# Attention's maxima further ahead of its scores, and the last down products moved in among them

### Which function is being tuned?

```python
def layer1(x):                                   # x: 2048 x 256
    xn = layernorm(x)
    # attention: 16 heads of 16, causal
    q = heads(xn @ W_q.T)
    c = xn @ W_dkv.T                             # latent of 64
    k, v = heads(c @ W_uk.T), heads(c @ W_uv.T)
    p = softmax(where(causal, q @ k.T, -inf) / 4)
    attn = (p @ v) @ W_o_w.T + W_o_b
    # feed-forward, 704 wide (padded to 768)
    g = (xn @ gate_w.T) * gate_s
    u = (xn @ up_w.T) * up_s
    down = ((silu(g) * u) @ down_w.T) * down_s
    return x + attn + down
```

### What does the change do?

LEADS goes from 8 to 16 for each query block. The step "into3" is taken out of the plan; its waits are put to the first later instructions of each engine that need them (the first "cx" of ScalarE, the first "ct" of VectorE, the first "fb" of TensorE). On SyncE the same wait, ahead of the load of the fourth pair's stacks, now asks for the last "v" step instead of the last "d1". The buffer ones_row moves ahead of wd1 in the allocation. The last block's two "d1" steps of two row tiles each become four "dn" steps of one row tile, which use one of the three banks of the maxima, with four additions "da" on VectorE: two stand among the first pair's scores, two at the second and fourth batch of value products.

```diff
-LEADS = (8, 8, 8, 8)
+LEADS = (16, 16, 16, 16)
 LAG = 3
+DOWN_AT = (2, 4)
+RING = ("mx", "mt", "ct", "fa", "fb", "dn")
...
-        plan += [("d1", b, 0)]
-        plan += nxt["xT"] + [("d1", b, 1)] + nxt["xT'"]
+        if b < NB - 1:
+            plan += [("d1", b, 0)] + nxt["xT"] + [("d1", b, 1)] + nxt["xT'"]
...
                 batch += 1
+                plan.append(("at", batch))
...
     for s in plan2:
-        if s == ("d1", b, 1):
-            plan.append(first[0])
         plan.append(s)
...
-    return stage1_plan() + plan + [("into3",)] + loads[EARLY:] + first[1:] + plan3
+    return stage1_plan() + plan + beside_downs(first, loads[EARLY:] + plan3)
+
+
+def beside_downs(first, plan):
...
+    b = NB - 1
+    downs = [("dn", b, i) for i in range(TPB)]
+    mixed, due, users = first[:2] + [downs.pop(0)] + first[2:] + [downs.pop(0)], [], 0
+    mixed += [("da", b, i) for i in range(2)]
+    for s in plan:
+        if s[0] == "at":
+            if s[1] in DOWN_AT:
+                s = downs.pop(0)
+                due.append((users + 3, ("da", *s[1:])))
+            else:
+                continue
+        if s[0] in RING:
+            mixed += [t for n, t in due if n <= users]
+            due = [(n, t) for n, t in due if n > users]
+            users += 1
+        mixed.append(s)
+    return mixed
...
+        ones_row = sb("ones_row", [HEADS, P], F32, s2)
         wd1 = sb("wd1", [P, 2, M1, D], F32R, s2)
-        ones_row = sb("ones_row", [HEADS, P], F32, s2)
...
         def stage2_over(eng):
-            for name, kinds in (("nat_done", "d1"), ("nat_free", "d1"), ("col_lo", "k"), ("T2_hi", "xT"), ("T2_lo", "xT"),
+            for name, kinds in (("nat_done", "v"), ("nat_free", "v"), ("col_lo", "k"), ("T2_hi", "xT"), ("T2_lo", "xT"),
...
-                elif kind == "into3":
-                    stage2_over(pe)
-                    wait(pe, "w2p_lo", ("w2p", 7))
...
+                elif kind == "dn":
+                    _, b, i = step
+                    wait(pe, "h2_lo", ("f1", b, M1 - 1))
+                    wait_bank(pe, step)
+                    product(pe, bank_of(step)[:, 0:D], lambda a, m: hT2[:, a, m, tiles(i)], lambda a, m: wd1[:, a, m, :], M1)\
+                        .then_inc(S["down2_done"], 1)
...
+                    wait(pe, "w2p_lo", ("w2p", 7))
...
+                elif kind == "da":
+                    _, b, i = step
+                    n = TPB * b + i
+                    wait(dve, "down2_done", ("dn", b, i))
+                    wait(dve, "xb2_done", ("xb2", b))
+                    dve.tensor_tensor(x[:, n, :], bank_of(("dn", b, i))[:, 0:D], x[:, n, :], ALU.add)\
+                        .then_inc(S["ffn_added"], 1)
...
                     wait(dve, "fin_done", step)
+                    if j == NB - 1:
+                        wait(dve, "ffn_added", ("da", j, i))
```

More of the change, by code:

```diff
@@ L95 @@
 SIGNALS1 = {
-    "into2": [("ones_set", 1), ("vv_set", 2)], "into3": [],
+    "into2": [("ones_set", 1), ("vv_set", 2)],
     "w": [("w_hi", 1), ("w_lo", 1)],
@@ L260 @@
     "mt": [("m_turned", 1), ("m_neg", 1)],
+    "dn": [("down2_done", 1)],
+    "da": [("ffn_added", 1)],
     "sx": [("s_done", 1), ("p_exp", 1)],
@@ L469, in build @@
                      "out": "nat_free", "wo": "nat_free", "v": "nat_free", "d1": "nat_free",
-                     "mx": "mx_red", "mt": "m_neg", "ct": "cx_norm", "fa": "fin_lo", "fb": "fin_sum"}
+                     "mx": "mx_red", "mt": "m_neg", "ct": "cx_norm", "fa": "fin_lo", "fb": "fin_sum",
+                     "dn": "ffn_added"}
         banks_of, before_in_bank = {}, {}
@@ L496, in wait_bank @@
             for user in before_in_bank[step]:
-                wait(pe, bank_free[user[0]], user)
+                done = ("da", *user[1:]) if user[0] == "dn" else user
+                wait(pe, bank_free[user[0]], done)
         block = ctx.enter_context(nc.Block())
@@ L800, in _ @@
                     stage1_over(act)
-                elif kind == "into3":
-                    stage2_over(act)
                 elif kind in ("w", "wp"):
@@ L920, in _ @@
                     s = j * PAIRS + p
+                    if s == 0:
+                        stage2_over(act)
                     if s >= 2:
@@ L981, in _ @@
                     stage1_over(dve)
-                elif kind == "into3":
-                    stage2_over(dve)
                 elif kind == "ln":
@@ L1184, in _ @@
                     prev = before(step, ("ct",))
+                    if not prev:
+                        stage2_over(dve)
                     if prev:
```

### Where does the old version spend its time?

One profiled execution on the slowest core, in us unless ns is written; L12 is line 12 of the kernel. 1 busy time (PEld: TensorE's weight loads), 2 busy tenths in 40 slices (PEclk: granted clock), 3 DMA queues, 4 the chain that ended last, 5 costly groups with the idle time before them and its releaser, 6 DMA issues.

```text
span 989.6 us, 17011 instructions
## 1 busy us (share of the span) xinstructions
PE 856.6 (87%) x5944; PEld 572.4 (58%) x5944; DVE 664.9 (67%) x1574; ACT 429.3 (43%) x624; POOL 237.2 (24%) x279
## 2 busy tenths in 40 slices
PE   3789989898758989887898999979999989999997
PEld 2568787787736878764654554435444445444444
DVE  5653847657577574756267588857888877878961
ACT  3331322323033232222243466535666655666775
POOL 3751725525144242422121011100101000000010
PEclk9799999899869999999768799959999979989999
DMA  9000000000121121231212112211212112111000
GB/s 307 2 0 2 0 2 0 1 1 1 57 93 65 64 82 61 93 123 57 80 56 76 36 61 63 61 33 55 63 37 69 56 41 63 42 42 42 1 2 23
DMA packets 26241, 49.81 MB, mean 50 GB/s; under 512 B 3312, under 2 KB 12272, under 8 KB 25376
## 3 DMA queue, kind: packets, MB, share of 16 engines
q1 hardware_dynamic: 26160, 48.72, 15.6%
HBM read 33.77 MB, written 14.81 MB: 49 GB/s over the span
## 4 chain that ended last, share of the span: by engine, by line
PE 59%; DVE 20%; issue 9%; ACT 4%; DMA 2%; POOL 2%; SPq 0%; DVEq 0%; ACTq 0%; POOLq 0%
PE bank L768 15%; PE bank L728 14%; PE bank L436 11%; PE pairB L436 5%; PE pairA L436 5%; DVE mxp L1165 5%; PE pairB L748 3%; PE pairA L748 2%; DMA qs<-mT 1%; PE bank L777 1%; DVE tg L1028 1%; DVE hr L1033 1%; DVE stat L940 1%; DVE xn L949 1%; DVE hr L1151 1%
## 5 line engine op out<-in xcount | busy, mean ns | idle before, releaser
L1165 DVE TENSOR_REDUCE mxp<-bank 128x1 f32<-128x512 f32 x384 | 243.3, 683 | 36.2 <-PE bank L728 35.1
L728 PE MATMUL bank<-ks,qs 48*128 48x512 f32 (+3 forms) x640 | 236.0, 438 | 34.2 <-DVE mxp L1165 12.8
L915 ACT ACTIVATE pr<-pairA 128x1024 f32<-128x1024 f32 (+1 forms) x160 | 150.3, 939 | 156.8 <-PE pairA L748 155.9
L728 PEld LDWEIGHTS bank<-ks,qs 48*128 48x128 f32 x640 | 112.4, 200 | 146.5 <-issue 137.4
L768 PE MATMUL bank<-pr,vv 128*32 128x256 f32 (+1 forms) x2304 | 181.1, 402 | 0.0
L1304 POOL TENSOR_SCALAR_AFFINE_SELECT pr<-pr 128x256 f32<-128x256 f32 x128 | 51.6, 408 | 459.7 <-ACT pr L915 459.4
L915 ACT ACTIVATE pr<-pairB 128x1024 f32<-128x1024 f32 (+2 forms) x160 | 136.0, 850 | 24.2 <-PE pairB L748 18.6
L1170 DVE CUSTOM_DVE_ANT_0 junk<-bank,cmask 128x128 bf16<-128x128 f32 (+3 forms) x256 | 117.4, 485 | 31.3 <-PE bank L728 30.3
L748 PE MATMUL pairA<-qs,ks 49*128 49x512 f32 (+1 forms) x320 | 106.5, 461 | 7.4 <-DMA qs<-mT 7.2
L768 PEld LDWEIGHTS bank<-pr,vv 128*32 128x32 f32 x2304 | 69.3, 115 | 71.9 <-issue 35.3
L748 PE MATMUL pairB<-qs,ks 49*128 49x512 f32 (+2 forms) x320 | 86.4, 402 | 3.4 <-ACT pr L915 2.5
(11 more groups left out here) (150 smaller groups left out, 1155.0 us busy)
## 6 DMA issues: line engine op xcount, KB each, us to landing
ks<-scr_k SPq DMA_DIRECT2D x16, 392.0 KB
scr_q<-qks SPq DMA_DIRECT2D x24, 256.0 KB
scr_k<-qks SPq DMA_DIRECT2D x24, 256.0 KB
qs<-scr_q SPq DMA_DIRECT2D x64, 96.0 KB
ks<-scr_k SPq DMA_DIRECT2D x16, 294.0 KB
ks<-scr_k SPq DMA_DIRECT2D x16, 196.0 KB
out_y<-yo SPq DMA_DIRECT2D x16, 128.0 KB, 1.7
ks<-scr_k SPq DMA_DIRECT2D x16, 98.0 KB
```

The costliest lines, as they stand in the source:

```text
L728: pe.matmul(bank_of(step)[:, 0:w], qs[slot][rows, tiles(i)], k_stack(j, p)[rows, c * BLK:c * BLK + w], start=True, stop=True).then_inc(S[" ...
L915: act.activation(pr[:, g % 4, :, off:], gu[g % 2][:, :, off:], ACT.Exp, scale=QK_SCALE)\
L1165: dve.tensor_reduce(to, scores[:], AX_X, ALU.max).then_inc(S["mx_red"], 1)
```

### How fast was the old version?

| | us |
|---|---|
| median of three runs | 1000.89 |
| lowest and highest run | 992.25, 1002.17 |
| the profiled execution's own time | 991.33 |
| its span in the trace | 989.6 |
| TensorE (PE) busy over the span | 856.6 |
| VectorE (DVE) busy | 664.9 |
| ScalarE (ACT) busy | 429.3 |
| GpSimd (POOL) busy | 237.2 |

### Faster or slower?

The kernel now needs 0.96% more time.

| | before | after |
|---|---|---|
| median, 20 runs each | 989.98 us | 1000.71 us |
| lowest and highest | 983.79, 1004.81 | 989.92, 1005.68 |
| ratio after to before | | 1.0096, 95% interval [1.0072, 1.0121] |
| profiled execution's own time | 991.33 us | 1005.61 us |

The account below looks back on a forecast made before the run. The prediction took TensorE as the limit where the change acts. From 1000.9 us it took 3 us at stage two's end and 5 us of waits for the row of maxima: about 993 us, range 981 to 1004.

Parts of the forecast that it names:

- only idle time or clock of TensorE can give anything: Where the change acts: TensorE is the limit and no product is taken away, so only its idle time or clock can give.
- 3 us from the end of stage two: Stage two's end: splitting the last down products and dropping the common wait saves 3 of at most 3.80 us TensorE idle time.
- the four additions cost nothing: VectorE: the four extra additions replace two of twice the width and cost nothing there.
- 5 us from the waits for the row of maxima: TensorE's four waits for the row of maxima, 7.2 us in all: the longer lead was taken to save 5 us.
- the longer lead brings each pair's maxima eight steps sooner at no price: Each pair's maxima, and the DMA putting them into the query stack, come eight steps sooner; 5 us taken, no cost counted.
- the term of -5 us: The sum's part for TensorE's waits for the row of maxima, 7.2 us in all, of which 5 us were taken.
- the 12.8 us in which TensorE waits for VectorE's maxima stay the same: TensorE's waits for maxima to free a bank, 12.8 us, stay about the same, as the number per score step doesn't change.
- The way to end slower: From 520 to 600 us tighter packing keeps the clock at 0.68, adding about 20 us; slower by over 1%: chance 0.12.

### Why was the prediction wrong?

The forecast was 993 us (981 to 1004), 8 us under a median of 1000.9. The change made the kernel slower: 1000.71 against 989.98 us over 20 runs each, ratio 1.0096 [1.0072, 1.0121]. That 1000.71 lies within the range is luck, since the starting median of three runs was 11 us too high.

**The main cause.** In the first query block a pair of heads has only four score steps, and the lead of 16 asks for a pair's stack 7 to 11 plan steps after its load was issued (for the block's last four pairs), where it had been 22 to 25. The load can't go out sooner, because there are only four stacks. TensorE waited 7.4 us for stacks, where it had waited 0.6, so what was won at the rows of maxima was lost again at the stacks; and in this block the stretch at the half clock grew: from 520 to 600 us the granted clock was 0.59 instead of 0.87. From the end of stage two's feed-forward on, TensorE was idle as long as before (51.91 us against 51.98) and 6.1 us longer busy with the same 3866 matmuls. With nothing changed but the lead of that one block put back to 8, the change cost nothing: 0.9973 [0.9917, 1.0028]. With nothing but the loads made late in the kernel before, it was slower by 2.2% [1.0145, 1.0293], with 12.8 us of such waits and a clock of 0.50 from 500 to 560 us, where the kernel before had 0.68 and 0.75. So the longer lead in the first block is the cause, and late stacks are enough to bring such a loss. That they are the whole of it isn't shown: with eight stacks in place of four for that block, and the longer lead kept, the ratio was 1.0031 [0.9982, 1.0080], which overlaps the interval of the whole change, and 4.6 us of stack waits and a row wait of 3.5 us were left. Whether the new order of the products costs something by itself stays open.

**That only idle time or clock of TensorE can give anything**, since no product is taken away: it was the second. The idle time stayed and the busy time grew.

**3 us from the end of stage two**, by splitting the last down products and dropping the common wait, were not there to be won. They were taken from 3.80 us of TensorE's idle time between 470 and 520 us, but in the first ten of them, in which the down products ran almost to their end, TensorE had none (the kernel before):

```profile
470.00:480.00 10.00, 10.00 (x62) 9.62 (x63) 0.97 (x4) 1.03 (x1) 0.41 (x1) 0.74 0.20 77
```

The 3.80 us lie behind 480 us, and 0.6 us of them are a wait for a stack and 0.65 us one for a row of maxima, which is also in the 5 us below. With the down pieces and the dropped common wait alone the kernel took 987.36 us, ratio 1.0018 [0.9974, 1.0062], so a gain of 3 us is not shown. **That the four additions cost nothing** missed too: they free the banks of the maxima, and TensorE waited 2.7 us for them there, 2.2 us in the whole change.

**5 us from the waits for the row of maxima.** The waits did go, 7.2 us before and none after, but no time came of it. With the long lead in all blocks but the first they fell from 9.7 to 1.4 us against the kernel with the down pieces alone, and the median only from 987.36 to 985.38 us, which the intervals don't separate: TensorE's idle time fell by 10.6 us and its busy time for the same products rose by 11.0.

**The step that failed** is that the longer lead brings each pair's maxima eight steps sooner at no price, which gave the term of -5 us. What comes sooner also needs its input sooner, and the prediction never looked at what the maxima read, the stacks. In place of a gain of 5 us the wait for stacks rose from 0.6 to 7.4 us and ate the 7.2 us of row waits, and busy time grew by 6.1 us. A sign stood in the trace before: TensorE's wait of 0.6 us for qs<-scr_q said that one load had already no time to spare.

**That the 12.8 us in which TensorE waits for VectorE's maxima stay the same** held in the sum, though that one row rose to 17.2 us. With all waits of the "mx" and "mt" products for maxima it is 12.8 + 4.4 + 2.6 = 19.8 us before and 17.2 + 1.3 + 0.6 + 0.5 = 19.6 us after.

**The way to end slower**, a low clock between 520 and 600 us, is what happened, but not by tighter packing: from 500 to 520 us TensorE was busy 15.41 us where it had been 19.55, and then came the half clock. The price was too high. By the prediction's own sum a clock of 0.59 there would cost 71.83 * 0.87 / 0.59 - 71.83 = 34 us; the loss was about 10, and the clock was higher in later blocks, from 0.86 to 0.95 between 600 and 700 us and from 0.92 to 1.00 between 800 and 900.

The Trainium skill, "TensorE: Matmul & The Clock Gate", in its part on the clock gate, says that the lower clock is the default and that activity releases it. The traces agree in part. The half clock did follow the waits: from 500 to 520 us after, TensorE was idle 4.59 us at a clock of 0.94, and then came 0.50. But busy time alone didn't bring the clock back: from 520 to 560 us it was busy 35.42 of 40 us and the clock stayed at 0.50 throughout, and in the kernel with the longer lead alone it was busy 19.53 us from 500 to 520 us at 0.50.

What stays open: how the price divides between waiting and clock. No run held the clock fixed. In the profile with late loads alone the span is 1017.1 - 989.6 = 27.5 us longer and 12.8 us of it are stack waits; at 0.60 against 0.80 over 120 us the clock accounts for up to (0.80 - 0.60) * 120 = 24 us more, so the two overlap. Split by busy and idle time from the last tanh on, the late loads cost 9.7 us of idle and 14.1 us of busy time, the longer lead alone 13.8 us of busy time with 4.3 us less idle; but these are one profile each, and the runs of the kernel before alone lie up to 28 us apart. What in the first query block keeps the clock low for so long was not tried by itself; that the stack waits alone do it is argued from the late loads, where nothing else was changed.

### What carries over to other kernels?

A prefetch distance is two distances: how far the consumer runs ahead, and how far its own input is loaded ahead. Lengthening the first on a ring of fixed size shortens the second, so count the steps from each load to its first use, in the stage with the shortest units, before and after. And set a lead by stage: the same lead of 16 is half of one pair's 32 maxima in the last block and all the maxima of two pairs in the first. A change worth under 1% needs more than three runs of the kernel before: here their median was 11 us off.

### What did the runs show of the hardware?

In these profiles late inputs cost more than the waits for them, as the same products took longer too. In the kernel with late loads alone, 12.8 us of stack waits went with 1.0219 of 990 us, some 22 us; the profile shows 9.7 us more idle time and 14.1 us more busy time of TensorE, for the same 3866 matmuls. In the kernel with the lead alone, 5.1 us of such waits took the place of 7.2 us of others, and the profile shows 13.8 us more busy time. In both the granted clock from 520 to 560 us was 0.50, where the kernel before had 0.75.

Idle time taken from TensorE wasn't time won. With the longer lead in all blocks but the first its idle time was 10.6 us less than with the down pieces alone, its busy time 11.0 us more, and the medians were 2.0 us apart.

A load of one pair's stacks took 4.04 us from its first issue to its first use, of which about 1 us was the issue of its four DMAs, one behind the other (500.66 to 501.69 us). That makes SyncE's queue something to plan as well: with the loads of five pairs issued one behind the other from 477.10 to 484.76 us, a row of maxima that was ready at 483.46 us went out 1.3 us late and took 4.49 us from issue to use where it had taken 2.38, and TensorE waited 3.5 us for it.
